# A hand-written order of all engines' work: another order, other PSUM banks and a pipeline of ten stages for eleven

## The chip, the cores and the metric
One Trainium2 chip, all 8 cores, one launch. Each core works on its own slice of the output (256 of 2048 tokens) but computes all that it needs from the shifted input, padded in front, so all cores run the same program with other data and never talk to each other. The metric is device time of the slowest core in microseconds; lower is better.

## The reference, cut to what matters
The input x is 2048 tokens of 128 values. Three residual parts follow each other:

```python
x = x + 0.5 * block(layernorm(x))          # block 0: six layers
x = x + attn(layernorm(x))                 # full causal attention, one head of 128
x = x + 0.5 * block(layernorm(x))          # block 1: the same six layers

# block, for each of 6 layers (16 heads of 64, window 32, hidden 341):
x = shift_tokens(x); q, k, v = split(x @ Wqkv)
q, k = rotary(l2norm(q) * qs), rotary(l2norm(k) * ks)
x = local_attention(q, k, v) @ Wo + x      # each window sees itself and the one before
x = (a * gelu(gate)) @ W2 + x              # a, gate = split(norm(shift_tokens(x)) @ W1 + b1)
```

All is in fp32. The kernel splits x and Wqkv into a rounded part and the rest and multiplies three of the four pairs.

## The kernel before
**Tiles.** A tile is 128 tokens. Block 0 runs all 16 tiles through six layers, 96 tile visits; block 1 only the last four (in its last three layers three), since only a core's own tokens are needed by then. Between them stands the full attention (`pe_causal`, `act_causal`, `dve_causal`), with a part called the seam that halves, adds and normalises block 0's result (`seam_half`, `seam_means`, `seam_centre`, `seam_square`, `seam_variance`, `seam_spreads`, `seam_scale`).

**A tile's way.** VectorE rounds x (`round_x`), GpSimd takes the rest (`rest_of_x`). TensorE projects q and k in four groups of 512 columns (`project_qk` 0 and 1 are q, 2 and 3 are k; three matmuls each, lines 335 to 337). ScalarE squares each (`squares`); VectorE sums the squares and multiplies by the cosine and sine tables (`sum_squares`, `cosine`, `sine`); GpSimd adds both (`rotate`), floors the sums, refines the roots that ScalarE guesses (`log_sums`, `first_guess`, `refine`) and normalises (`normalise_qk`). TensorE transposes (`transpose_q`, `transpose_k`, line 347), ScalarE places the result (`place_q`, `place_k`, and `halo` for the window before). `scores` (mask matmuls line 374, scores line 381, tiles of 64 rows and 32 columns of the array), `row_max`, `less_max`, `exponentials`, `sum_of_exp`, `inverse_sum`, `normalise_p`, `transpose_p`, `place_p`. `project_v` makes the values, `place_v` copies them, and SyncE's queue moves rows by DMA (`carry_v`, `move_v`). `p_times_v` (line 405, tiles of 64 columns), `place_o`, `project_out` (line 418), `add_attention`. Then the second half: `mean` (425), `less_mean`, `ln_squares`, `variance` (438; at a layer's first tile twelve bias matmuls, 435), `variance_eps`, `ln_root`, `spread` (444), `over_deviation`, `ffn_gate` and `ffn_up` (449), `gelu`, `hidden`, `ffn_down` (471), `add_ffn`.

In what follows V0 and V1 are the two halves of `project_v`; QK0 to QK3 the four parts of `project_qk`; Tq, Tk, Tp the transposes of q, k and P with their half; S0 and S1 the two halves of `scores` (S0 with the masks); values is `p_times_v`, out `project_out`, and gate, up and down the three feed-forward groups.

**What sets the order.** Each engine's queue is written out by hand in a `full_step` (block 0) and a `layer_step` (block 1). In block 0 every engine runs `full_step(s, at)` for s = 0, 1, ...; `at[k]` is the tile that entered k steps ago, so `run(at[5], scores, 0)` works on the tile of five steps back. The number of stages is `STAGES`. The engines' steps aren't tied to each other: each instruction waits for what it reads and for what it overwrites, by semaphores, and otherwise an engine goes on in its own order. So the letter k only orders work within an engine. `CHUNKS_AT` says at which steps of a layer the next layer's six chunks of Wqkv are rounded (VectorE, `round_weights`) and split (GpSimd, `split_weights`); `weights(s - 3, 0)` shifts that per engine.

**Banks.** All eight PSUM banks of 128x512 fp32 are handed out by number in `BANKS`, one set for block 0. `take_bank` makes TensorE wait until the last reader of that bank's last content is done:

```python
def take_bank(pe, b, *read):
    for s, value in bank_read[b]:
        pe.wait_ge(s, value)
    bank_read[b] = read
    return banks[b]
```

In the seam the banks are given by `SEAM_MEAN_BANKS`, `SEAM_VARIANCE_BANK` and `SEAM_SPREAD_BANKS`; the nine projections of the full attention (`JOBS`, kind, chunk, bank) follow the spreads on TensorE: spreads 0, 1, 2, jobs 0 (K, chunk 0, bank 2), 1 (V, chunk 0, bank 4) and 2 (bank 1), then spread 3. On VectorE the order is scaling of chunk 0, ten steps of `seam_late_roots`, scaling of chunks 1, 2 and 3.

In VectorE's step 0 of block 0, `dve_norm_scale` for chunks 1 to 3 (six operations) stands ahead of `round_x`; chunk 0 (two operations) was scaled before the block.

Of the kernel before, what the change touches and what calls it, by code (L numbers as in the profile page):

```python
# [28 lines left out]
P = 128  # L29
# [23 lines left out]
def bass_macaron(nc, x_t, keep, pad, real, w_qkv, w_o, w_1, w_2, vecs, qk_scales, trig, rebase, mask, ident, causal,  # L53
# [9 lines left out]
    with ctx:  # L63
# [91 lines left out]
        awvt, awproj = gate[:, 0, :], gate[:, 1, :]  # L155
# [84 lines left out]
        STAGES = 11  # L240
        LAYER_STAGES = 4
        CHUNKS_AT = {1 + k: (k,) for k in range(W_CHUNKS)}
# [3 lines left out]
        BANKS = [[Banks(qk=[0, 4, 7, 2], v=[1, 3], q=[6, 1], k=[5, 4], s=[5, 6], p=[2, 1], o=[0, 3], y=0, mean=7, var=7, spread=3, gate=1, up=5, down=3)],  # L246
# [80 lines left out]
        def pe_block(pe, blk):  # L327
# [147 lines left out]
            def full_step(s, at):  # L475
                if s == 4:
                    values_and_out(pe)
                run(at[5], scores, 0)
                run(at[5], transpose_q, 1)
                run(at[8], ffn_down)  # L480
                run(at[7], variance)
                if final(at[7]):
                    seam_means(pe, 2)
                run(at[3], project_qk, 0)
                run(at[5], transpose_k, 1)
                run(at[6], transpose_p, 1)
                run(at[3], project_qk, 2)
                run(at[6], transpose_p, 0)
                if final(at[6]):
                    seam_means(pe, 0)  # L490
                run(at[7], spread)
                if final(at[7]):
                    seam_variance(pe, 1)
                run(at[5], scores, 1)
                run(at[3], project_qk, 1)
                run(at[3], project_qk, 3)
                run(at[7], ffn_gate)
                run(at[6], p_times_v)
                if final(at[6]):
                    seam_means(pe, 1)  # L500
                run(at[5], project_v, 0)
                run(at[7], ffn_up)
                if final(at[7]):
                    seam_variance(pe, 2)
                run(at[4], transpose_q, 0)
                run(at[6], project_out)
                run(at[4], transpose_k, 0)
                run(at[5], project_v, 1)
                run(at[6], mean)
                if final(at[6]):  # L510
                    seam_variance(pe, 0)
# [108 lines left out]
        def act_block(act, blk):  # L620
# [102 lines left out]
            def full_step(s, at):  # L723
                if s == 2:
                    place_values_and_out(act)
                run(at[2], place_q, 1)
                run(at[0], squares, 0)
                run(at[2], place_k, 1)
                run(at[3], place_p, 1)
                run(at[3], place_p, 0)  # L730
                run(at[0], squares, 2)
                run(at[0], squares, 1)
                if final(at[4]):
                    seam_square(act, 2)
                run(at[4], gelu)
                run(at[1], halo)
                run(at[0], squares, 3)
                run(at[3], place_o)
# [3 lines left out]
                run(at[2], exponentials, 1)  # L742
# [3 lines left out]
                run(at[2], place_v, 0)  # L746
                run(at[2], place_v, 1)
                run(at[3], ln_squares)
                run(at[0], log_sums)
                run(at[0], first_guess)  # L750
# [145 lines left out]
        def dve_block(dve, blk):  # L896
# [117 lines left out]
            def full_step(s, at):  # L1014
                run(at[5], less_mean)
                run(at[2], cosine, 1)
                run(at[4], inverse_sum, 0)
                run(at[2], sine, 1)
                run(at[2], cosine, 3)
# [3 lines left out]
                run(at[2], sine, 3)  # L1023
                run(at[0], round_x)
                run(at[6], add_ffn)
                run(at[1], sum_squares, 0)
                weights(s - 3, 0)
                run(at[5], over_deviation)
                if final(at[5]):
                    seam_centre(dve, 2)  # L1030
                    seam_half(dve, 3)
                run(at[1], sine, 0)
                run(at[1], cosine, 0)
                run(at[3], row_max, 1)
                run(at[3], row_max, 0)
                run(at[1], sum_squares, 1)
                run(at[3], less_max, 0)
                run(at[3], less_max, 1)
                run(at[1], sum_squares, 2)
                run(at[1], cosine, 2)  # L1040
                run(at[1], sum_squares, 3)
                for p in range(3):
                    if final(at[p]):
                        seam_half(dve, p)
                if final(at[4]):
                    seam_centre(dve, 0)
                run(at[5], hidden)
                if final(at[5]):
                    seam_variance_eps(dve)
                run(at[1], sine, 2)  # L1050
                run(at[3], sum_of_exp, 1)
                if final(at[4]):
                    seam_centre(dve, 1)
                run(at[4], add_attention)
                run(at[3], inverse_sum, 1)
                run(at[3], sum_of_exp, 0)

            def layer_step(s, at):
# [93 lines left out]
                if s > 0:  # L1152
                    weights(s, 0)
# [995 lines left out]
```

## Time and profile before
| | |
|---|---|
| runs, us | 2082.4 (median), 2080.01, 2176.78 |
| profiled execution | 2080.67 us |
| its span, slowest core | 2078.9 us (cores 2069.0 to 2078.9) |
| TensorE, weight loads | 1971 us (95%), 1690 us (81%) busy |
| VectorE, ScalarE, GpSimd | 1782 (86%), 1670 (80%), 1730 us (83%) busy |
| first projection of block 0 | 35.7 us |
| block 0's last feed-forward add | 1579.1 us |
| block 1 | from about 1650 us |

Everything below is read on core 0, the slowest. Times are microseconds from the span's start; x16 behind a row means sixteen instructions. The engines' names in rows are PE (TensorE's matmuls), PEld (its weight loads), DVE (VectorE), ACT (ScalarE), POOL (GpSimd) and SP (SyncE). TensorE's matmuls overlap, and their ends are modelled; the distance from one group's start to the next one's is what a group takes.

### The profile page before, as it was taken

How to read it: one execution, taken by the hardware profiler on the slowest of the kernel's cores; microseconds unless marked ns; L12 is line 12 of the kernel's file. 1: busy time of each engine (PE TensorE's matmuls, PEld its weight loads, DVE VectorE, ACT ScalarE, POOL GpSimd, SP SyncE). 2: the span in 40 equal slices, each digit the busy share in tenths (PEclk: the TensorE clock that was granted, in tenths of full speed). 3: DMA queues.
4: the chain of work that ended last, by engine and by line, in shares of the span. 5: the costliest groups of instructions: out<-in, count | busy, mean ns of one | idle time of the engine just before them, and what ended most of it. 6: DMA issues, size and time to landing. Idle time of an engine off the chain costs nothing. (4 is left out here: it accounts for less than half of the span.)

```text
span 2078.9 us, 88244 instructions; the slowest of 8 cores (2069.0 to 2078.9 us)
## 1 busy us (share of the span) xinstructions
PE 1971.1 (95%) x32727; PEld 1690.1 (81%) x32727; DVE 1782.1 (86%) x4317; ACT 1670.3 (80%) x3210; POOL 1730.2 (83%) x2192
## 2 busy tenths in 40 slices
PE   4999999999999999999999999999999789987887
PEld 3788888888888888888888888888886567776776
DVE  6899899999999999999999999999984679777874
ACT  1799888988989988898898998888884368776774
POOL 4999888998889988899988998899971489877863
PEclk7999999999999999999999999999999999999998
DMA  6111212112121121211212112211211021121111
GB/s 169 38 41 44 73 49 58 44 51 71 41 70 42 44 75 45 62 43 50 72 41 71 41 43 81 55 46 42 73 41 29 1 61 54 43 81 58 49 47 27
DMA packets 69065, 112.51 MB, mean 54 GB/s; under 512 B 9914, under 2 KB 39362, under 8 KB 66979
## 3 DMA queue, kind: packets, MB, share of 16 engines
q1 hardware_dynamic: 68644, 106.86, 18.1%
q8 instruction: 268, 4.39, 0.9%
q14 instruction: 153, 1.25, 0.2%
HBM read 46.93 MB, written 0.13 MB: 23 GB/s over the span
## 5 line engine op out<-in xcount | busy, mean ns | idle before, releaser
L1221 POOL TENSOR_TENSOR qk<-raw,scratch 128x512 f32<-128x512 f32 x468 | 599.8, 1282 | 59.9 <-PE bank L347 42.4
L1260 POOL TENSOR_TENSOR qk<-qk,inv 128x512 f32<-128x512 f32 x468 | 480.0, 1048 | 0.2 <-POOL inv L1248 0.2
L628 ACT ACTIVATE scratch<-bank 128x512 f32<-128x512 f32 x468 | 268.0, 595 | 168.4 <-PE bank L337 152.4
L335 PE MATMUL bank<-w_hi,x_hi 128*128 128x512 f32 x702 | 336.0, 479 | 21.6 <-issue 7.5
L919 DVE TENSOR_TENSOR scratch<-bank,tab 128x256 f32<-128x256 f32 x936 | 345.2, 410 | 2.9 <-issue 0.6
L928 DVE TENSOR_REDUCE sums<-scratch 128x8 f32<-128x512 f32 x468 | 315.4, 676 | 15.9 <-ACT scratch L628 12.3
L909 DVE TENSOR_TENSOR raw<-bank,tab 128x512 f32<-128x512 f32 x468 | 317.0, 679 | 0.4 <-ACT scratch L628 0.3
L1266 POOL TENSOR_TENSOR scratch<-scratch,rinv 128x512 f32<-128x512 f32 x234 | 243.1, 1043 | 76.3 <-DVE rinv L951 47.2
L617 ACT ACT_TABLE_LOAD x230 | 295.1, 1283 | 6.6 <-issue 2.5
L347 PE MATMUL bank<-identf,qk 128*128 128x128 f32 x1872 | 285.7, 278 | 10.2 <-POOL qk L1260 5.2
L336 PE MATMUL bank<-w_lo,x_hi 128*128 128x512 f32 x702 | 283.0, 403 | 0.0
L686 ACT ACTIVATE pT<-bank 64x512 f32<-64x512 f32 x468 | 276.4, 591 | 7.9 <-PE bank L347 2.3
L337 PE MATMUL bank<-w_hi,x_lo 128*128 128x512 f32 x702 | 281.8, 401 | 0.0
L405 PE MATMUL bank<-pT,v_area 128*64 128x64 f32 x7488 | 249.8, 226 | 22.1 <-issue 11.3
L405 PEld LDWEIGHTS bank<-pT,v_area 128*64 128x64 f32 x7488 | 233.5, 140 | 42.2 <-issue 42.2
L347 PEld LDWEIGHTS bank<-identf,qk 128*128 128x128 f32 x1872 | 216.9, 142 | 38.5 <-issue 8.3
L418 PE MATMUL bank<-oT,wo 128*128 128x128 f32 x1872 | 229.4, 276 | 1.3 <-issue 1.0
L418 PEld LDWEIGHTS bank<-oT,wo 128*128 128x128 f32 x1872 | 219.7, 192 | 2.5 <-issue 1.1
L381 PEld LDWEIGHTS bank<-kT,qT 64*32 64x32 f32 x14976 | 163.9, 106 | 52.2 <-issue 50.8
L381 PE MATMUL bank<-kT,qT 64*32 64x64 f32 x14976 | 201.8, 225 | 4.3 <-issue 4.1
L449 PEld LDWEIGHTS bank<-fxn,w 128*128 128x128 f32 (+1 forms) x1404 | 183.1, 181 | 22.6 <-DVE fxn L989 4.0
L449 PE MATMUL bank<-fxn,w 128*128 128x128 f32 (+1 forms) x1404 | 196.1, 279 | 1.5 <-DVE fxn L989 1.4
(163 smaller groups left out, 3665.8 us busy)
## 6 DMA issues: line engine op xcount, KB each, us to landing
v_area<-v_area SPq DMA_DIRECT2D x234, 192.0 KB, 3.3
wraw<-w_qkv_dram SPq DMA_DIRECT2D x12, 1536.0 KB, 8.2
v_area<-v_area SPq DMA_DIRECT2D x105, 128.0 KB, 2.3
trig_sb<-trig_dram SPq DMA_DIRECT2D x96, 128.0 KB, 3.3
wo<-w_o_dram SPq DMA_DIRECT2D x12, 512.0 KB, 4.6
w<-w_dram SPq DMA_DIRECT2D x12, 341.0 KB
w<-w_dram SPq DMA_DIRECT2D x12, 128.0 KB
xm<-x_t_dram SPq DMA_DIRECT2D x1, 1024.0 KB, 5.7
```

The source lines that it names most:

```text
L335: nc.tensor.matmul(out[:, :], hi, w_part(w_hi, a.L, k), start=True, stop=False)
L347: last = nc.tensor.transpose(bank[:, j * P:(j + 1) * P], src[:, j * P:(j + 1) * P], identf[:, :])
L381: last = nc.tensor.matmul(out[i][place:place + WINDOW, j * P + u * 64:j * P + u * 64 + 64], qT[rows, pr, WINDOW * w:WINDOW * (w + 1)], kT[ ...
L405: last = nc.tensor.matmul(banks[d.bank.o[wl]][64 * i:64 * i + 64, pr * 64:(pr + 1) * 64], src[:, pr // PPH, first_col:first_col + DH], pT[ ...
L418: last = nc.tensor.matmul(bank[:, 0:TILE], wo[:, d.L % 2, pr, :], oT[:, pr, :], start=(pr == 0), stop=(pr == PAIRS - 1))
L449: last = nc.tensor.matmul(bank[0:n, k * TILE:(k + 1) * TILE], w1[:, f.L % 2, first_col + off:first_col + off + n], fxn[:, :], start=True, ...
L617: nc.scalar.preload_act_table_set(name)
L909: nc.vector.tensor_tensor(heads(cosp[:, i, :]), heads(banks[a.bank.qk[i]][:, :]), over_heads(tab[:, i // 2 * 2, :]), ALU.mult).then_inc(co ...
L919: last = nc.vector.tensor_tensor(heads(sinp[:, i, :])[:, :, o * half:(o + 1) * half], heads(banks[a.bank.qk[i]][:, :])[:, :, (1 - o) * hal ...
L928: nc.vector.tensor_reduce(ssq[:, i, :], heads(sq[:, i % 2, :]), AX_X, ALU.add).then_inc(ssq_done[i], 1)
L1221: nc.gpsimd.tensor_tensor(qk[:, i, :], cosp[:, i, :], sinp[:, i, :], ALU.add).then_inc(rope_done[i], 1)
L1260: nc.gpsimd.tensor_tensor(heads(qk[:, i, :]), heads(qk[:, i, :]), per_head(rnorm[:, i, :]), ALU.mult).then_inc(norm_done[i], 1)
```

## The change
The order of every engine's `full_step` is another, with other stage numbers; `STAGES` is 10; block 0's banks and the seam's are others; the chunks of the weights come three steps later in a layer on `CHUNKS_AT`, with other shifts. `values_and_out` takes bank 2 by number. `awvt` and `awproj` name their columns, `weights(s - 0, 0)` is written for `weights(s, 0)` and `FOR_SCORES` is computed in another way, all three with the same result. `layer_step` is otherwise unchanged on all engines, and so are all operations.

The new orders (the old ones are in the functions above):

```diff
-        STAGES = 11
+        STAGES = 10
-        CHUNKS_AT = {1 + k: (k,) for k in range(W_CHUNKS)}
+        CHUNKS_AT = {4 + k: (k,) for k in range(W_CHUNKS)}
-        BANKS = [[Banks(qk=[0, 4, 7, 2], v=[1, 3], q=[6, 1], k=[5, 4], s=[5, 6], p=[2, 1], o=[0, 3], y=0, mean=7, var=7, spread=3, gate=1, up=5, down=3)],
+        BANKS = [[Banks(qk=[1, 3, 7, 4], v=[2, 1], q=[3, 6], k=[0, 4], s=[5, 0], p=[6, 2], o=[6, 1], y=6, mean=1, var=0, spread=7, gate=7, up=5, down=2)],
...
+                run(at[6], project_v, 1)
+                run(at[5], transpose_q, 1)
+                run(at[3], project_qk, 1)
                 run(at[5], scores, 0)
+                run(at[5], transpose_k, 1)
+                run(at[3], project_qk, 0)
+                run(at[8], spread)
+                run(at[7], project_out)
+                run(at[8], ffn_gate)
+                run(at[6], transpose_p, 1)
+                run(at[5], scores, 1)
+                run(at[6], transpose_p, 0)
+                run(at[3], project_qk, 3)
+                run(at[7], mean)
+                run(at[3], project_qk, 2)
+                run(at[9], ffn_down)
+                run(at[6], p_times_v)
                 run(at[7], variance)
+                run(at[4], transpose_q, 0)
+                run(at[8], ffn_up)
                 run(at[5], project_v, 0)
                 run(at[4], transpose_k, 0)
...
+                run(at[3], place_v, 1)
+                run(at[3], place_v, 0)
+                run(at[1], log_sums)
                 run(at[2], place_q, 1)
+                run(at[1], first_guess)
+                run(at[0], squares, 1)
                 run(at[0], squares, 0)
                 run(at[2], place_k, 1)
+                run(at[5], gelu)
                 run(at[3], place_p, 1)
                 run(at[3], place_p, 0)
+                run(at[1], halo)
                 run(at[0], squares, 2)
+                run(at[4], ln_squares)
                 run(at[0], squares, 3)
+                run(at[2], exponentials, 1)
                 run(at[3], place_o)
                 run(at[2], exponentials, 0)
                 run(at[1], place_q, 0)
                 run(at[1], place_k, 0)
...
+                run(at[4], sum_of_exp, 1)
+                run(at[0], round_x)
+                run(at[4], inverse_sum, 1)
+                run(at[4], sum_of_exp, 0)
+                run(at[4], inverse_sum, 0)
+                run(at[6], over_deviation)
+                run(at[1], sum_squares, 1)
+                run(at[1], cosine, 1)
+                run(at[1], sine, 0)
+                run(at[5], add_attention)
+                run(at[1], sum_squares, 0)
+                run(at[1], cosine, 0)
+                run(at[3], row_max, 0)
+                run(at[3], row_max, 1)
                 run(at[5], less_mean)
+                run(at[3], less_max, 0)
+                run(at[1], sine, 1)
+                run(at[7], add_ffn)
+                run(at[3], less_max, 1)
+                run(at[1], cosine, 2)
                 run(at[5], variance_eps)
+                run(at[1], sum_squares, 3)
                 run(at[1], sum_squares, 2)
+                weights(s - 2, 0)
+                run(at[6], hidden)
                 run(at[1], sine, 2)
+                run(at[1], sine, 3)
+                run(at[1], cosine, 3)
...
+                run(at[0], rest_of_x)
+                run(at[2], normalise_qk, 0)
+                run(at[2], normalise_qk, 2)
+                run(at[2], normalise_qk, 1)
+                weights(s - 3, 0)
+                run(at[2], normalise_qk, 3)
+                run(at[5], ln_root)
+                run(at[1], rotate, 0)
+                run(at[1], floor_sums)
+                run(at[1], rotate, 1)
+                run(at[1], refine, 1)
+                run(at[0], tables)
+                run(at[3], normalise_p, 1)
+                run(at[3], normalise_p, 0)
+                run(at[1], refine, 2)
+                run(at[1], rotate, 3)
+                run(at[1], refine, 3)
+                run(at[1], rotate, 2)
+                run(at[1], refine, 4)
...
+                run(at[1], next_trig)
+                run(at[3], move_v, 1)
+                run(at[2], carry_v)
+                run(at[2], move_v, 0)
+                next_w(s - 4)
+                run(at[8], next_wo)
+                run(at[8], next_ffn)
...
-        SEAM_MEAN_BANKS, SEAM_VARIANCE_BANK, SEAM_SPREAD_BANKS = (4, 2, 4, 7, 5), 6, (2, 4, 0, 5)
+        SEAM_MEAN_BANKS, SEAM_VARIANCE_BANK, SEAM_SPREAD_BANKS = (3, 4, 3, 4, 5), 1, (3, 4, 2, 5)
```

## Rows read from the trace of the kernel before

**Rows 1.** Stretch, length, then busy time (instructions) of each engine, clock, DMA, GB/s

```profile
400.00:1200.00 800.00, 799.05 (x14053) 701.43 (x14052) 739.39 (x1807) 711.31 (x1372) 735.42 (x938) 1.00 0.19 54
```

**Rows 2.** TensorE's waits, 60 to 1540 us: sum, times, longest

```profile
PE bank L405 <- issue: 2.6, 3, 1.9
...
PE bank L425 <- DVE xB L957: 0.7, 2, 0.3
```

**Rows 3.** Order of time, TensorE: values products of tiles 1 and 92 (start, length)

```profile
90.96 2.09 PE L405 MATMUL bank<-pT,v_area 128*64 128x64 f32 x64
...
1525.57 2.08 PE L405 MATMUL bank<-pT,v_area 128*64 128x64 f32 x64
```

**Rows 4.** Order of time, TensorE, one step of block 0

```profile
815.54 0.82 PE L449 MATMUL bank<-fxn,w 128*128 128x128 f32 x6
816.29 2.09 PE L405 MATMUL bank<-pT,v_area 128*64 128x64 f32 x64
818.31 0.50 PE L335 MATMUL bank<-w_hi,x_hi 128*128 128x512 f32 x1
818.65 0.39 PE L336 MATMUL bank<-w_lo,x_hi 128*128 128x512 f32 x1
...
823.13 0.38 PE L425 MATMUL bank<-xB,mean_w 128*128 128x128 f32 x2
823.45 0.39 PE L374 MATMUL bank<-maskb,spreadb 64*128 64x512 bf16 x2
...
827.08 0.60 PE L347 MATMUL bank<-identf,scratch 128*128 128x128 f32 x4
827.44 0.48 PE L335 MATMUL bank<-w_hi,x_hi 128*128 128x512 f32 x1
827.76 0.40 PE L336 MATMUL bank<-w_lo,x_hi 128*128 128x512 f32 x1
...
831.15 0.82 PE L449 MATMUL bank<-fxn,w 128*128 128x128 f32 x6
```

**Rows 5.** Order of time, TensorE, borders that only block 1 has

```profile
1677.70 0.39 PE L337 MATMUL bank<-w_hi,x_lo 128*128 128x512 f32 x1
1678.02 0.86 PE L381 MATMUL bank<-kT,qT 64*32 64x64 f32 x64
...
1956.43 0.66 PE L347 MATMUL bank<-identf,qk 128*128 128x128 f32 x4
1956.85 0.48 PE L335 MATMUL bank<-w_hi,x_hi 128*128 128x512 f32 x1
```

**Rows 6.** Order of time, ScalarE, one step of block 0

```profile
819.77 1.28 ACT L617 ACT_TABLE_LOAD   x1
...
827.82 2.41 ACT L686 ACTIVATE pT<-bank 64x512 f32<-64x512 f32 x4
830.25 1.09 ACT L628 ACTIVATE scratch<-bank 128x512 f32<-128x512 f32 x2
```

**Rows 7.** DMA issues: count, KB each, us from issue to landing

```profile
v_area<-v_area SPq DMA_DIRECT2D x105, 128.0 KB, 2.3
```

**Rows 8.** Order of time, VectorE and TensorE, start of block 0

```profile
28.93 5.64 DVE L1525 TENSOR_TENSOR xA<-xT,bank 64x512 f32<-64x512 f32 x8 [1.21 <-PE bank L1494]
34.59 0.36 DVE L894 CAST x_hi<-xA 128x128 fp32r<-128x128 f32 x2
...
51.84 2.11 PE L347 MATMUL bank<-identf,qk 128*128 128x128 f32 x8 [4.09 <-POOL qk L1260]
```

**Rows 9.** Order of time, TensorE and VectorE, start of the full attention

```profile
1583.77 1.92 PE L1736 MATMUL bank<-xT,awq 128*128 128x512 f32 x2
...
1584.69 1.28 DVE L1623 TENSOR_TENSOR xT<-xT,bank 128x512 f32<-128x512 f32 x2
...
1585.51 0.77 PE L1733 MATMUL bank<-wvp,xT 128*128 128x128 f32 x2
```

More of the change, by code:

```diff
@@ L154, in bass_macaron @@
         wvp = sb("wvp", [P, P])
-        awvt, awproj = gate[:, 0, :], gate[:, 1, :]
+        awvt, awproj = gate[:, 0, 0:P], gate[:, 1, 0:P]
         on2 = fxh
@@ L483, in full_step @@
                     seam_means(pe, 2)
[L484 to L500, printed above, removed]
-                run(at[5], project_v, 0)
[L502 to L506, printed above, removed]
+                run(at[4], transpose_q, 0)
+                run(at[8], ffn_up)
+                if final(at[8]):
+                    seam_variance(pe, 2)
+                run(at[5], project_v, 0)
                 run(at[4], transpose_k, 0)
[L508 to L511, printed above, removed]
             def layer_step(s, at):
@@ L725, in full_step @@
                     place_values_and_out(act)
+                run(at[3], place_v, 1)
+                run(at[3], place_v, 0)
+                run(at[1], log_sums)
                 run(at[2], place_q, 1)
+                run(at[1], first_guess)
+                run(at[0], squares, 1)
                 run(at[0], squares, 0)
                 run(at[2], place_k, 1)
+                if final(at[5]):
+                    seam_square(act, 2)
+                run(at[5], gelu)
                 run(at[3], place_p, 1)
                 run(at[3], place_p, 0)
+                run(at[1], halo)
                 run(at[0], squares, 2)
[L732 to L736, printed above, removed]
+                run(at[4], ln_squares)
                 run(at[0], squares, 3)
+                run(at[2], exponentials, 1)
                 run(at[3], place_o)
@@ L1022, in full_step @@
                     dve_norm_scale(dve, range(1, CHUNKS))
[L1023 to L1038, printed above, removed]
-                run(at[1], sum_squares, 2)
[L1040 to L1048, printed above, removed]
+                run(at[1], sum_squares, 3)
+                run(at[1], sum_squares, 2)
+                weights(s - 2, 0)
+                run(at[6], hidden)
+                if final(at[6]):
                     seam_variance_eps(dve)
                 run(at[1], sine, 2)
[L1051 to L1056, printed above, removed]
+                run(at[1], sine, 3)
+                run(at[1], cosine, 3)
             def layer_step(s, at):
@@ L1165, in layer_step @@
                 if s > 0:
-                    weights(s, 3)
+                    weights(s - 0, 3)
                 run(at[0][0], sine, 1)
@@ L1627, in values_and_out @@
             pe.wait_ge(ld_causal, 3 * 16)
-            bank = take_bank(pe, BANKS[0][0].down, (wvp_placed, 2))
+            bank = take_bank(pe, 2, (wvp_placed, 2))
             nc.tensor.matmul(bank[:, 0:P], awvt, awproj, start=True, stop=True).then_inc(wvp_done, 1)
@@ L1632, in place_values_and_out @@
             act.wait_ge(wvp_done, 2)
[L1633 removed]
+            nc.scalar.activation(wvp[:, :], banks[2][:, 0:P], ACT.Copy).then_inc(wvp_placed, 1)
         def chunk(buf, j):
@@ L1651, in bass_macaron @@
         JOBS = [(K_, 0, 2), (V_, 0, 4), (K_, 1, 1), (K_, 2, 3), (V_, 1, 2), (K_, 3, 4), (Q_, 3, 1), (V_, 2, 2), (V_, 3, 3)]
-        FOR_SCORES = 1 + JOBS.index((Q_, 3, 1))
+        FOR_SCORES = 1 + [kind for kind, j, b in JOBS].index(Q_)
         FIRST_Q = TILES - QT
```

66 lines of the change are left out of this document (24 added, 42 removed).

## The prediction
> **What bounds the kernel now.** I read the busy times by stretch first [rows 1]: from 400 to 1200 us TensorE is busy 799 of 800 us, and VectorE 92%, ScalarE 89%, GpSimd 92%. A busy TensorE is modelled, so the second view is who waited for whom: between 60 and 1540 us TensorE's longest entry is 2.6 us, and its seven entries sum to 6.6 us [rows 2]. The third view is one step of block 0 in order of time, where the starts of consecutive groups give what each group really takes of TensorE: from one gate projection (815.54) to the next (831.15) is 15.61 us, and every start in between follows the one before it at that group's usual distance [rows 4]. Between the values products of tiles 1 and 92 lie 91 steps in 1434.6 us [rows 3]; nearly all are 15.6, and each layer's first tile adds 1.2 for its twelve bias matmuls. So block 0, 1540 of the span's 2079 us, goes at the rate at which TensorE issues. Nothing that another engine does earlier can shorten a step; only the borders between TensorE's groups, a new stall, and the two ends of the block can change the time.
>
> **TensorE's step, border by border.** The operations are the same, so I price only what a group costs more or less because of its neighbour [rows 4].
> Projections: a fp32 group of four transposes ahead of one takes 0.36 (827.08 to 827.44) and not 0.44, and the projection's first matmul 0.32 (827.44 to 827.76) and not the 0.23 it takes behind another projection. These cancel to 0.01. The old order has three such borders and one projection behind a projection, the new one six and none: +0.02.
> Leaving a group that uses part of the array: values or scores into a projection cost 0.34 for its first matmul (818.31 to 818.65), 0.11 over 0.23; scores into transposes 0.06, as the transposes ahead of a projection then take 0.42 and not 0.36 [rows 5]. Old: first scores into transposes, second scores into a projection, values into a projection, 0.28 together. New: both scores into transposes (0.12), values into variance. That last border is in no row; between 0 and 0.2, I take 0.07, near scores into transposes, since both go to a whole-array fp32 group. Sum 0.19, a saving of 0.09.
> Entering one: gate ahead of values takes 0.75 (815.54 to 816.29) against 0.66 elsewhere, mean ahead of the masks 0.32 (823.13 to 823.45) against 0.22, and I take the same 0.10 for spread ahead of scores: 0.28. New: projection into the masks (a projection's last matmul ahead of scores took 0.32 against 0.23 [rows 5]), transposes into scores, down into values, 0.09 to 0.10 each: 0.27, saving 0.01; their bound is 0 to 0.2 each.
> Together -0.08 us a step, 15.54 for 15.62; with the bounds -0.2 to +0.1. Over 91 steps: -7 us (-18 to +9).
> The Trainium skill, "TensorEngine Tiling (Array Packing)", section Key Properties, says that changing the tiling mode drains TensorE. Counted so, both orders have three such groups a step and the sum would be 0; the rows show that the exit's price depends on what follows.
>
> **Does the new order keep TensorE fed?** I laid TensorE's new groups end to end with these costs and counted for each input what must happen in between, with back-to-back starts of the rows as durations. Offsets within a step, us: V1 0, Tq1 0.8, QK1 1.1, S0 2.0, Tk1 3.1, QK0 3.5, spread 4.3, out 4.4, gate 6.2, Tp1 6.9, S1 7.4, Tp0 8.2, QK3 8.6, mean 9.4, QK2 9.6, down 10.3, values 11.1, variance 13.1, Tq0 13.4, up 13.8, V0 14.4, Tk0 15.2, end 15.54.
> ScalarE is the tightest loop. From the gate's end (6.9) it must do gelu 0.8, the four copies of P 2.43 (827.82 to 830.25 [rows 6]), halo 0.45, two squares and LN's square 1.4, a table load 1.28 [rows 6], exponentials 0.5 and the O copies 1.1: 7.9, plus 0.2 of latency and 0.1 of signal, 8.2 us. TensorE needs bank 1, which the O copies free, at V1, 8.65 us behind the gate. Slack 0.45. Behind V1 wait all of TensorE's queue. Other slacks, found in the same way: P copied before values 0.6; q placed before QK1 reuses bank 3 0.5; k placed before S0 0.9; VectorE's over_deviation before gate 1.0; cosines free bank 1 before mean 0.6; GpSimd's normalise_p before Tp1 1.2; norm before Tq0 about 2; rotate of the next tile waits for Tq1 about 1 us, inside GpSimd's 1.3 us of idle. The V carry by DMA is now asked for at the values' end (13.3) and lands 2.3 later [rows 7]; it must be in before V1's copy, about 0.9 later again. Of the queues' moved steps, the weights' splitting comes in GpSimd's steps 7 to 12 of a layer, when 15.2 of 15.54 us are filled, and SP's next weights wait for a split that is then long done: nothing. Near the old block's end, TensorE's mean waited twice for VectorE's add, 0.7 us in all [rows 2], because `seam_half` lies ahead of it; the new order gives that add 3.2 us between out and mean and not 1.2: -1 us.
>
> **Start of block 0.** Today VectorE's eight scaling operations, 28.93 to 34.57, go ahead of the first `round_x` (34.59) [rows 8], as it is late in step 0. The new order has `round_x` second, ahead of six of the eight: TensorE's first projection can start when the spreading is done, about 31.5, and VectorE's first sum of squares follows the scaling directly: about 3 us earlier. The first transposes come at about 48.6 for 51.84 [rows 8]. They and the third tile's projections no longer have scores between them: up to 3 us more, -3 to -6.
> **End of block 0.** On TensorE the path from a tile's first projection to its down is 6.6 steps for 5.0. So more is left behind the last projection: counted in groups, 3.8 us more behind the last Tq0, of which TensorE's idle at the end (3 of 43 us) and the last tile's latency chain hide part: +0 to +4, I take +2. With the start: -3 (-7 to +3).
> **Seam.** The first projection of the full attention (job 0) takes bank 2. Bank 2 was freed by the scaling of chunk 0; it now holds chunk 2's spread, whose scaling comes behind ten steps of roots. TensorE would start job 0 not at 1583.77 but when VectorE's pair of scalings (1584.69, 1.28 long) ends, 1586.0 [rows 9]. Job 1, which today waits for the first of that pair and starts at 1585.51, then starts at 1586.9: +1 us (0 to +1.5), and TensorE is full behind it, so it isn't given back. Block 1's order is unchanged line by line: 0.
>
> **Sum.** The profiled run took 2080.67 us, the span 2078.9, and the median shown is 2082.4. -7 - 1 - 3 + 1 = -10: 2080.67 - 10 = 2070.7, given as 2071. Bounds: -18 - 1 - 7 + 0 = -26 and +9 - 0 + 3 + 1.5 = +14.
>
> **Rivals.**
> Slower: the ScalarE loop doesn't close. If the O copies come 0.45 us later than I count, each further tenth is paid in every step; at 0.75 later it costs 0.3 x 91 = 27 us less the 10: 2098. For it: two table loads a step sit in this loop, and 14 of 15.5 us are filled. Against: the sum is made of measured starts. It decides from 0.45 us, and reaches 2% from about 0.55 a step.
> The change does nothing that counts: borders not in the rows eat the 0.09, start and seam cancel: 2079 to 2086.
> Larger gain: TensorE was not really full. The weight loads are busy 701 of 800 us [rows 1], 88%. If a third of that idle closed, 0.65 us a step, the time would be 2080 - 59 = 2021. Against it: the starts in the step leave no hole, and a fixed order repeats to 0.01 us.
> The Trainium skill, "Perfetto Trace Analysis", section Identifying the Most-Contended Engine, holds the busy share of the weight loads, not that of matmuls, to be the measure of TensorE's headroom. By it this rival would be the likely one; the starts of consecutive groups speak against it here.
>
> **How the numbers follow.** Forecast 0.70, slower loop 0.13, nothing 0.12, larger gain 0.05. The range takes in the forecast's bounds (2055 to 2095), where the second and third mostly lie too, and ends on the slow side at 2097; about 0.05 is left below and 0.10 above. 2% is 42 us, about what a measurement can tell from no change: faster by it only with the larger gain, 0.05; slower by it only if the loop misses by over a microsecond, 0.05; within it 0.90.
>
> **What would show it.** Distances between the values products of 15.5 to 15.6 (the step); TensorE's waits still under 10 us in block 0 (the feed), a bank wait ahead of V1 behind O copies if the loop fails; the first projection near 31.5 and first transposes near 48.6 (the start); job 0 at once behind the scaling of chunk 2 (the seam). I would be wrong most by a chain of short latencies that I counted too small, as every engine is filled to nine tenths.

## The result and the profile after

The changed kernel took 2099.11 us (median of 4 runs, 2096.36 to 2225.44), the kernel before, run beside it, 2082.77: ratio 1.0084, 95% interval 1.0069 to 1.0099. It is slower by some 17 us; forecast were 10 us less. The longest execution of each kernel (2225.44, and 2176.78 before) is one in which the cores of one die were granted a lower clock, and no ratio uses such executions.

The profiled execution of after has a span of 2098.3 us on its slowest core, core 4 (core 1 has the same). The answer to [rows 1] on that core, from 400 to 1200 us (length, busy time of TensorE, its weight loads, VectorE, ScalarE, GpSimd; clock, DMA share, GB/s), shows 7 us of holes where there was 1:

```profile
400.00:1200.00 800.00, 792.73 (x13920) 691.62 (x13910) 742.74 (x1791) 705.53 (x1359) 728.18 (x929) 1.00 0.19 54
```

The answer to [rows 2], TensorE's waits on core 4 from 90 to 1500 us (line, what it waited for, sum, times, longest), names them. The first is a wait of the values product for the DMA that moves V, and no row of before has it under this name:

```profile
PE bank L405 <- DMA v_area<-v_area: 12.4, 8, 3.5
PE bank L347 <- issue: 0.6, 2, 0.4
PE bank L405 <- issue: 0.4, 2, 0.2
```

On the other seven cores this wait sums to 8.0 to 14.8 us.

The order of time answers [rows 8] (first transposes), [rows 3] (values of tile 1) and [rows 9] (job 0, the scaling ahead of it, job 1):

```profile
49.15 0.67 PE L347 MATMUL bank<-identf,qk 128*128 128x128 f32 x4 [4.05 <-POOL qk L1263]
...
86.03 2.08 PE L405 MATMUL bank<-pT,v_area 128*64 128x64 f32 x64 [0.26 <-DVE fxc L965]
...
1602.12 1.28 DVE L1626 TENSOR_TENSOR xT<-xT,bank 128x512 f32<-128x512 f32 x2
...
1603.54 2.05 PE L1739 MATMUL bank<-xT,awq 128*128 128x512 f32 x2 [1.52 <-DVE xT L1626]
1605.38 1.91 PE L1736 MATMUL bank<-wvp,xT 128*128 128x128 f32 x8
```

With such starts the 20 us are placed. "Before" is its core 0, "after" its core 4, both the slowest; tiles are counted from 0.

| start of | before | after | after - before | new in this stretch |
|---|---|---|---|---|
| values, tile 1 | 90.96 | 86.03 | -4.9 | -4.9 |
| values, tile 90 | 1493.48 | 1497.12 | +3.6 | +8.6 |
| values, tile 95 (last) | 1564.89 | 1576.37 | +11.5 | +7.8 |
| job 0 | 1583.77 | 1603.54 | +19.8 | +8.3 |
| last values of block 1 | 2058.16 | 2077.60 | +19.4 | -0.3 |

The start gained what was forecast. The steps lost 9 us instead of gaining 7. From tile 90 to job 0 it lost 16 where +2 was forecast (end +2, seam +1, less 1 for the mean's waits). The last row is a sum of two: from job 0 to the first values of block 1 it takes 1.8 us more, and block 1 itself 2.1 less, which is within what the cores of the kernel before differ by there (373.9 to 378.9 us).

**The wait in the steps.** SyncE's issues ahead of the first of these waits, after on core 4 (start, length; L1418 moves a half of V, 192 KB, L1382 loads 1536 KB of the next layer's weights, L1398 a table), and TensorE's values ten us later:

```profile
233.20 0.51 SPq L1418 DMA_DIRECT2D v_area<-v_area  x1
233.76 0.97 SPq L1382 DMA_DIRECT2D wraw<-w_qkv_dram  x1
234.78 0.42 SPq L1398 DMA_DIRECT2D trig_sb<-trig_dram  x1
235.31 0.52 SPq L1418 DMA_DIRECT2D v_area<-v_area  x1
...
245.86 1.35 PE L405 MATMUL bank<-pT,v_area 128*64 128x64 f32 x39 [3.50 <-DMA v_area<-v_area]
```

And before, on core 0, where both halves (L1415, x2) go ahead of the load (L1379):

```profile
238.94 1.88 SPq L1415 DMA_DIRECT2D v_area<-v_area  x2
240.87 0.58 SPq L1379 DMA_DIRECT2D wraw<-w_qkv_dram  x1
```

The new order of SyncE moves half 0, issues the loads, and moves half 1 in its next step. By the trace's times from issue to landing, a weight load takes 8.3 us in the median and a half's move 2.7; the 2.3 of [rows 7] are the carry's. Here the load landed 9.4 us after its issue, at 243.1, the move issued behind it took 10.0, to 245.3, and the values started at 245.86. The Trainium skill, "DMA: Bandwidth & Descriptors", section Queues, rings and completion order, says that each DMA engine consumes its ring in order. The landings of this case agree: the move issued at 233.20, ahead of the load, took 2.6 us, and the one behind it 10.0.

**The end of block 0.** VectorE, then TensorE, on core 4 of after. `seam_half` (L1535) stands ahead of the second score subtraction (L940), and variance (L438) has S's bank 0, so it waits for that subtraction: 2.22, 2.17 and 0.79 us in three tiles.

```profile
1530.59 2.44 DVE L1535 SCALAR_TENSOR_TENSOR xm<-xA,xm 64x512 f32<-64x512 f32 x2
1533.05 0.69 DVE L940 TENSOR_TENSOR scratch<-bank,mx 128x512 f32<-128x512 f32 x1
...
1533.89 0.35 PE L438 MATMUL bank<-mean_w,fxsq 128*128 128x1 f32 x2 [2.22 <-DVE scratch L940]
```

Behind the last values the clock has a share as well. The columns are those of [rows 1]; the stretches run from the last values to job 0, after on core 4 and before on core 0:

```profile
1576.37:1603.54 27.17, 22.03 (x188) 18.57 (x189) 14.50 (x47) 6.88 (x15) 3.37 (x3) 0.86 0.15 40
1564.89:1583.77 18.88, 16.57 (x169) 14.10 (x168) 9.61 (x31) 7.56 (x16) 2.83 (x2) 0.99 0.21 58
```

From 1596 to 1608 us the granted clock of after is 0.50, the lower of TensorE's two levels (1.2 and 2.4 GHz); in the four us ahead of that TensorE was at work for 2.38. How much of the 8.3 us this is, no run isolates. In e12 below, the same stretch takes 24.0 to 24.2 us on the four cores granted 0.93 and 26.2 on the four granted 0.83 to 0.85.

**A border that differs by core.** A plain step takes 15.53 on the odd cores, forecast 15.54. But on the even cores most take 15.6, and one distance makes the difference: the first scores to Tk1 took 0.90 on core 4 of after (441.49 to 442.39) and 0.79 on its core 5:

```profile
441.17 0.39 PE L374 MATMUL bank<-maskb,spreadb 64*128 64x512 bf16 x2
441.49 0.97 PE L381 MATMUL bank<-kT,qT 64*32 64x64 f32 x64
442.39 0.66 PE L347 MATMUL bank<-identf,qk 128*128 128x128 f32 x4
```

```profile
436.54 0.39 PE L374 MATMUL bank<-maskb,spreadb 64*128 64x512 bf16 x2
436.86 0.86 PE L381 MATMUL bank<-kT,qT 64*32 64x64 f32 x64
437.65 0.66 PE L347 MATMUL bank<-identf,qk 128*128 128x128 f32 x4
```

From 300 to 1400 us it averages 0.88 on cores 0, 2, 4 and 6 and 0.80 to 0.82 on cores 1, 3, 5 and 7. Before it was 0.79 on all eight (scores into Tq1). The second scores take 0.79 on all cores of after too.

The time isn't lost between the groups, though. The weight loads of the 64 score matmuls themselves take 0.80 on core 4 and 0.70 on core 5:

```profile
441.49 0.80 PEld L381 LDWEIGHTS bank<-kT,qT 64*32 64x32 f32 x64 [0.23 <-issue]
436.86 0.70 PEld L381 LDWEIGHTS bank<-kT,qT 64*32 64x32 f32 x64 [0.23 <-issue]
```

From the start of the first score matmul to that of the last it is 0.71 to 0.78 us in the long groups and 0.64 in the short ones, and most of the difference lies among the last six; from the last one to Tk1 it is 0.15 in both. "The border" below is the whole distance, from the first scores to what follows.

### The profile page after: what moved, and what is told of

It reads as the page before. It is cut to its first block and busy times, and to the rows that moved or that the text cites. A ratio compares the mean times of both kernels' runs of the same rounds, so it can differ in the third digit from the quotient of the medians.

```text
span 2098.3 us, 88236 instructions; the slowest of 8 cores (2079.4 to 2098.3 us)
## 1 busy us (share of the span) xinstructions
PE 1975.0 (94%) x32727; PEld 1685.6 (80%) x32727; DVE 1800.3 (86%) x4317; ACT 1666.5 (79%) x3208; POOL 1729.5 (82%) x2192
## 5 line engine op out<-in xcount | busy, mean ns | idle before, releaser
L628 ACT ACTIVATE scratch<-bank 128x512 f32<-128x512 f32 x468 | 277.7, 596 | 179.9 <-PE bank L337 164.2
L919 DVE TENSOR_TENSOR scratch<-bank,tab 128x256 f32<-128x256 f32 x936 | 340.0, 412 | 0.5
L928 DVE TENSOR_REDUCE sums<-scratch 128x8 f32<-128x512 f32 x468 | 309.6, 680 | 11.1 <-ACT scratch L628 7.6
L347 PE MATMUL bank<-identf,qk 128*128 128x128 f32 x1872 | 288.8, 279 | 10.8 <-POOL qk L1263 5.9
L347 PEld LDWEIGHTS bank<-identf,qk 128*128 128x128 f32 x1872 | 222.8, 146 | 52.8 <-POOL qk L1263 9.9
L381 PE MATMUL bank<-kT,qT 64*32 64x64 f32 x14976 | 207.8, 224 | 5.0 <-issue 3.5
L381 PEld LDWEIGHTS bank<-kT,qT 64*32 64x32 f32 x14976 | 170.5, 105 | 52.1 <-issue 51.0
L449 PEld LDWEIGHTS bank<-fxn,w 128*128 128x128 f32 (+1 forms) x1404 | 170.7, 184 | 5.2 <-DVE fxn L989 3.3
```

The source lines that it names most:

```text
L347: last = nc.tensor.transpose(bank[:, j * P:(j + 1) * P], src[:, j * P:(j + 1) * P], identf[:, :])
L381: last = nc.tensor.matmul(out[i][place:place + WINDOW, j * P + u * 64:j * P + u * 64 + 64], qT[rows, pr, WINDOW * w:WINDOW * (w + 1)], kT[ ...
L449: last = nc.tensor.matmul(bank[0:n, k * TILE:(k + 1) * TILE], w1[:, f.L % 2, first_col + off:first_col + off + n], fxn[:, :], start=True, ...
L919: last = nc.vector.tensor_tensor(heads(sinp[:, i, :])[:, :, o * half:(o + 1) * half], heads(banks[a.bank.qk[i]][:, :])[:, :, (1 - o) * hal ...
L928: nc.vector.tensor_reduce(ssq[:, i, :], heads(sq[:, i % 2, :]), AX_X, ALU.add).then_inc(ssq_done[i], 1)
```

## The experiments

Ratios are to the kernel before on the same chip, with the 95% interval.

**e1, the loads behind V.**
```
-   move_v 1; carry_v; move_v 0; next_w(s - 4); next_wo; next_ffn
+   move_v 1; next_w(s - 5); next_wo; next_ffn; carry_v; move_v 0
```


> The changed kernel with one edit in SyncE's order: the loads of the next layer's weights are issued one step later and behind the move of V's second half, ahead of the carry and the move of the first half, so that no load stands between the two halves of a tile. Theory L (loads ahead of V): in the changed kernel nine values groups waited for a DMA of V, 13.5 us on core 4 and 8.0 to 16.0 on the others, each time behind a weight load; here all nine waits are gone, a step of the plain kind everywhere, and the time falls from 2099 to about 2086 (ratio to the kernel before 1.002). Rival P (the pipeline): with ten stages the V copy is simply asked for sooner than it lands, whatever stands in the queue; then the waits stay at 8 us or more and the time within 3 us of 2099. Rival O (overlap): the waits go but what they covered comes out elsewhere, under 5 us gained.

Measured 2086.61, ratio 1.0032 (1.0021 to 1.0044): theory L. Core 0 (the slowest), TensorE's waits from 90 to 1500 us, and SyncE's issues at the same place:

```profile
PE bank L347 <- issue: 0.2, 1, 0.2
PE bank L405 <- issue: 0.2, 1, 0.2
```

```profile
231.79 0.51 SPq L1418 DMA_DIRECT2D v_area<-v_area  x1
232.35 1.05 SPq L1398 DMA_DIRECT2D trig_sb<-trig_dram  x1
233.50 0.51 SPq L1418 DMA_DIRECT2D v_area<-v_area  x1
234.06 0.58 SPq L1382 DMA_DIRECT2D wraw<-w_qkv_dram  x1
```

What is left of the steps: values 1 to 90 take 1396.3 us on core 0, before 1402.5; the forecast's -7 would be 1395.5. Cores 5 and 7 take 1390.6 and 1390.0 (before 1402.1 and 1399.5): they have the short border and besides hardly any wait of the values, of which the kernel before had 2.6 us [rows 2]. Cores 1 and 3 have the short border too, but 3.9 and 3.6 us of such waits left, and take 1395.5 and 1393.9. So the loads were the steps' loss; that e1 is still slower than the kernel before comes from the end of block 0, which is as in the changed kernel, and on core 0 from 5 us more in block 1 (383.3 for 377.9; on core 5 it took 371.2, at a granted clock of 0.98 for core 0's 0.96).

**e4, the same order put into the kernel before.**
```
-   next_trig; carry_v; move_v 0; move_v 1; next_w(s - 10)
+   next_trig; move_v 1 (of the tile before); carry_v; move_v 0; next_w(s - 10)
```


> The kernel before with one edit in SyncE's order: the move of V's second half stands in the next step, behind the loads of the next layer's weights, as in the changed kernel; all else is the kernel before. Theory L: the values groups now wait for a DMA of V some nine times as in the changed kernel, 8 to 16 us in all, and the time rises from 2083 to 2091 to 2098 (ratio 1.004 to 1.007). Rival P: in the old order the values group comes later behind V's copy, the second half still lands in time, no waits for V and a time within 2 us of 2083.

Measured 2116.99, ratio 1.017 (1.0155 to 1.0185), more than expected. Core 7's waits from 90 to 1500 us:

```profile
PE bank L405 <- issue: 27.3, 10, 3.9
```

The mechanism works alone in the old pipeline (the profile calls the releaser "issue" here; the first of these moves landed 9.8 us after its issue, at 251.0, and the values started at 251.5). Much of the rest of the 34 us is the clock. In nine of the ten the values group behind the wait took 3.3 to 3.7 us for 2.09, 12.8 us in all by their starts; with the 27.3 that is about the 39.9 us by which values 1 to 90 take longer than on core 7 of the kernel before. The stretches of the first one (core 7, columns as in [rows 1]) show TensorE at work for 1.15 of 5 us and then a granted clock of 0.72, between its levels of 2.4 and 1.2 GHz:

```profile
247.00:252.00 5.00, 1.15 (x16) 0.95 (x16) 4.04 (x7) 3.07 (x7) 4.23 (x5) 0.88 0.41 157
252.00:256.00 4.00, 4.00 (x69) 3.80 (x65) 0.00 (x0) 1.12 (x3) 0.00 (x0) 0.72 0.02 5
```

The clock doesn't fall behind every such hole. On core 1 of e4 the group was as long in two of the ten. In the changed kernel the 3.50 us of core 4 had no such price: the clock stayed at 1.00 and the group behind took its usual 2.0 us to the next one's start.

```profile
242.00:246.00 4.00, 0.50 (x8) 0.34 (x8) 2.53 (x6) 3.19 (x5) 2.93 (x3) 1.00 0.23 77
246.00:250.00 4.00, 4.00 (x80) 3.75 (x80) 1.70 (x5) 2.01 (x4) 1.34 (x2) 1.00 0.15 33
```

**e2, the half steps of the seam.**
```
     less_mean; less_max 0; sine 1; add_ffn
-    seam_half 0, 1, 2
     less_max 1; cosine 2; variance_eps; sum_squares 3; sum_squares 2
+    seam_half 0, 1, 2
```


> The changed kernel with one edit in VectorE's order: in the last tiles' steps the half steps of the seam's first three chunks stand behind the score subtraction, the second cosine and the square sums instead of ahead of them. Theory H: TensorE's variance waited 2.22, 2.17 and 0.79 us for the second subtraction, because the half step stood ahead of it and both use bank 0; here these waits are under 0.3 us each, last values to last residual add falls from 20.0 us by 4 to 5, and the time from 2099 to about 2094 (ratio 1.006). Rival C (the chain of the last tiles): the end of the block hangs on the chain values, output, mean, variance, gate, down of the last tile and the extra step in it, so the waits go but last values to last add stays at 19 us or more and the time within 2 us of 2099. Rival S: the half steps come later and the seam's means or centres wait for them, time 2099 to 2102.

Measured 2096.50, ratio 1.0075 (1.0054 to 1.0096), too near to 1.0084 to tell. The trace tells: on core 0 the variance has no wait left, and values 90 to 95 take 72.9 us for 77.3 on core 0 of the changed kernel (before 71.4). The wait was worth 4.4. But last values to last add stays at 20.3 (before 14.9): theory H for the wait, C for the rest, and job 0 then waits longer, 2.4 us:

```profile
PE bank L1739 <- DVE xT L1626: 2.4, 1, 2.4
PE bank L405 <- ACT pT L686: 1.6, 3, 0.6
```

**e3, Tk1's waits ahead of the scores.**
```
+   wait norm 3, cosine 3, sine 3
    scores 0
-   wait norm 3, cosine 3, sine 3
    transpose_k 1
```


> The changed kernel with one edit in TensorE's order: the three semaphore waits of Tk1 (norm 3, cosine 3, sine 3) stand ahead of the scores' mask group instead of between the last score and Tk1. Theory W: TensorE's queue gets only a little ahead in the burst of short score matmuls, and three waits behind it, one more than stood there before, cost the 0.08 to 0.12 us by which the border from the scores to Tk1 is longer than 0.79 in most steps; here it is 0.79 or less in all steps, the mask's border does not grow, and the time falls by 0.1 x about 70 steps, 6 to 8 us, to about 2092 (ratio 1.0045). Rival A: the gap belongs to the operations (banks, the kind of matmul before and after), then it stays at 0.86 to 0.92 in most steps and the time at 2099. Rival M: the wait moves, the border comes down and the mask's grows by as much, time at 2099; if cosine 3 is the last to arrive there, 2100 to 2106.

Measured 2140.01, ratio 1.0289 (1.0275 to 1.0304): far off every theory. The border fell to 0.80 on core 0, but cosine 3, the end of VectorE's step, comes only just ahead of the mask, and where VectorE also splits weights it comes later. Core 0, waits from 90 to 1500 us, and one of them:

```profile
PE bank L379 <- DVE raw L915: 44.1, 36, 1.5
```

```profile
387.72 0.39 PE L379 MATMUL bank<-maskb,spreadb 64*128 64x512 bf16 x2 [1.33 <-DVE raw L915]
388.04 0.86 PE L386 MATMUL bank<-kT,qT 64*32 64x64 f32 x64
388.83 0.44 PE L347 MATMUL bank<-identf,qk 128*128 128x128 f32 x2
```

So the changed order has a slack that my count had not: cosine 3 ends 1.2 us ahead of Tk1 in a plain step and 0.1 to 0.9 us ahead in a layer's weight steps (changed kernel, core 4), where Tk1 did wait for it at times (0.1 to 0.4).

**e5, Tk1 in bank 2; e6, one wait less.** Both on top of e1.
```
e5:  - k=[0, 4]                 + k=[0, 2]
e6:  + wait norm 3 ; scores 0   - wait norm 3 ; transpose_k 1
```


> The changed kernel with the loads of e1 and one more edit: Tk1's bank is 2 instead of 4. Bank 4 is last read by cosine 3 and sine 3, the end of VectorE's step; bank 2 by the copy of V0, long done, so Tk1 waits for two semaphores (the kind that stood behind the first scores before) and never for cosine 3. Theory W (the waits behind the burst of scores): the border from the first scores to Tk1, 0.86 to 0.92 in most steps on cores 0, 2, 4 and 6 and 0.79 on the odd cores, is 0.79 on all, and the slowest core gains 0.1 x about 65 steps and 0.1 to 0.3 in two steps of a layer, so 7 to 9 us: from e1's 2086.6 to about 2079 (ratio to the kernel before 0.9995). Rival A (the operations themselves, or something else that the even cores have): the border stays at 0.87 to 0.91 there, only the true waits for cosine 3 go, time 2085. Rival T: Tp1, which now needs Tk1's copy gone from bank 2, waits for ScalarE, time 2088 to 2095.

> The changed kernel with the loads of e1 and the wait for norm 3 alone put ahead of the scores' mask group (it has long come by then); the waits for cosine 3 and sine 3 stay behind the scores. If the number of waits behind the burst makes the border from the first scores to Tk1 long (theory W by count), two are left and the border is 0.79 on the even cores too, time from e1's 2086.6 to about 2080. If it is the two semaphores of VectorE that came only about one us before (theory R, recent), the border stays at 0.87 to 0.91 and the time at 2086 to 2087.

Measured: e5 2083.87, 1.0014 (1.0002 to 1.0025); e6 2084.91, 1.0015 (0.9997 to 1.0033). The border's mean on the even cores is 0.86 in e5 and 0.87 in e6 (e1: 0.87): neither bank nor number of waits, so W by count is refuted. That no wait at all behind the scores would help isn't refuted by them: e3, with none there, has 0.80, but its scores also start later. The trace points elsewhere, as the time is lost ahead of the last score. e5 removes the true waits for cosine 3.

**e7, the start alone, in the kernel before.**
```
+   round_x
    if s == 0: dve_norm_scale(dve, range(1, CHUNKS))
    sine 3
-   round_x
```
`round_x` moves in every step, but only step 0 has the scaling.


> The kernel before with one edit: in VectorE's step 0 the rounding of the first tile stands ahead of the scaling of the other three chunks, as in the changed kernel. By the forecast's term for the start the first projection comes 3 to 5 us sooner, and with a step that is bound by TensorE alone the whole run keeps it: 2083 to 2079 (ratio 0.998 to 0.9985). Rival: the second and third tile then wait for their scaling and TensorE stands there for the same time, so the values of the second tile come as before (90.96) and the time is 2083.

Measured 2077.36, ratio 0.9986 (0.996 to 1.0012). The interval holds 1. By the traces of the slowest cores, values of tile 1 start at 86.36 for 90.96 and those of tile 90 at 1489.01 for 1493.48. The cores differ by 2.5 us at tile 1 in the kernel before; in the median of all eight it is 2.8 us sooner at tile 1 and 4.0 at tile 90. The gain stays through the block.

**e8, all of it; e12, without the last tile's edit.**
```
e12: e1 + e2 + e5, and SEAM_SPREAD_BANKS (3, 4, 2, 5) -> (2, 4, 3, 5)
e8:  e12, and seam_centre 2, seam_half 3, seam_square 2, seam_variance 2
     behind hidden, gelu and down of the last tile
```


> The changed kernel with every edit that should help: e1's loads, e5's bank 2 for Tk1, e2's half steps behind the second subtraction, the spreads of the seam in banks 2, 4, 3, 5 (so that job 0 no longer waits for chunk 2's scaling), and in the last tile's steps the third centre, its square and its variance behind the last tile's hidden product and down projection, not ahead of them. Sum from 2099: loads -12.5, Tk1 -7, half steps -4.5, last tile's chain -2, seam -1: 2072 (ratio 0.995, 0.993 to 0.997). If the terms of the last tiles don't add (the chain of the last tile sets the end), 2076. If Tk1's border has another cause, 2079.

> e8 without its last edit: the third centre, its square and its variance stand where the changed kernel has them, ahead of the last tile's hidden product. In e8's trace the last add came 19.4 us behind the last values, as against 20.0, since the epsilon add ahead of it now waited, and the root of the seam was the same 21 us behind; so the edit should be worth nothing: the first job 25 to 26 us behind the last values as in e8, time 2074 to 2076 (ratio 0.997). If it is worth the 2 us by which the hidden product came sooner, 2077.

Measured: e8 2074.68, 0.9971 (0.9959 to 0.9984); e12 2075.92, 0.9975 (0.9965 to 0.9985). Both are 0.3% below the kernel before, with intervals that exclude 1; e8 is 2.7 us above the sum that I expected. The start alone gave the old kernel 0.9986 (e7), so of the rest of the new order, mended, little is left: on the slowest core the steps are 9 us shorter, and from the last values to job 0 it takes 25.3 us for 18.9. The wait ahead of job 0 is gone (e8, core 3: 1578.63, no wait). The last tile's edit moved the hidden product but not the root, whose wait follows it; it is worth nothing measurable.

**e9 to e11, what stands beside the border.** Each is e12 with one exchange.
```
e9:  TensorE   transpose_k 1 ; project_qk 0   ->  project_qk 0 ; transpose_k 1
e10: VectorE   round_x ; inverse_sum 1        ->  inverse_sum 1 ; round_x
e11: GpSimd    refine 1 ; tables              ->  tables ; refine 1
```


> e8 without its last edit (loads, Tk1 in bank 2, half steps, spread banks), and QK0 ahead of Tk1 in TensorE's order, so that a projection and not a turn stands behind the first scores. If the long border on the even cores belongs to a turn behind scores at this place, the scores to QK0 take 0.79 on all cores, and with 0.03 more for the new borders around Tk1 the slowest core gains about 5 us on e8's 2074.7: 2070 (ratio 0.995). If it belongs to the place (what the other engines do at that moment), the border is 0.86 to 0.91 on the even cores again and the time 2075 to 2078.

> As e9 but with TensorE's order of e8, and in VectorE's order the reciprocal of sum 1 ahead of the rounding of x, so that nothing of VectorE ends in the 0.1 us ahead of Tk1 where the reciprocal ended in every long step. If that end is what lengthens the border, it is 0.79 on the even cores and the time 2068 to 2070; if not, 0.86 to 0.91 and 2075.

> As e10 but with VectorE's order of e8, and in GpSimd's order the tables ahead of the first refinement, so that behind rotation 1 no short operation starts within 0.2 us ahead of Tk1. If GpSimd's operation there is what lengthens the border, it is 0.79 on the even cores and the time 2068 to 2070 (the refinement 0.8 us later is not waited for); if not, 0.86 to 0.91 and 2075.

Measured: e9 2080.70, 0.9993 (0.9983 to 1.0002); e10 2078.64, 0.9982 (0.9972 to 0.9992); of e11 only two executions can be compared, 2076.75 and 2076.89, and there is no ratio. e9 is slower than either of its theories: a step takes 15.59 for 15.53 on core 5, as the scores now stand ahead of a projection (its first matmul 0.34) and Tk1 no longer does (0.44 for 0.41). The border's mean on the even cores is 0.87 in all three, on the odd ones 0.79. Not the operation behind the scores, nor the reciprocal, nor the refinement.

**e13 and e14, what stands ahead of it.** Again e12 with one exchange.
```
e13: transpose_q 1 ; project_qk 1 ; scores 0  ->  project_qk 1 ; transpose_q 1 ; scores 0
e14: transpose_q 1 ; project_qk 1 ; scores 0  ->  transpose_q 1 ; scores 0 ; project_qk 1
```


> e12 with Tq1 and QK1 exchanged in TensorE's order, so that a turn and not a projection stands ahead of the mask and the first scores. If what TensorE did just ahead of the scores lengthens the border, it is 0.79 on the even cores and the time 2069 to 2071 (from e12's 2075.9); if the place in the step does, 0.86 to 0.91 and 2075 to 2077.

> e12 with QK1 behind the first scores instead of ahead of them: the scores start 1.1 us sooner against the other engines' work, and QK1 comes about 1.1 us later. If the border hangs on the moment (what the others do while the scores end), it is 0.79 on the even cores and the time 2069 to 2071, unless ScalarE, whose squares wait for QK1, becomes late by it: then TensorE waits ahead of V1 or Tq1 and the time is 2078 or more. If the border hangs on the scores' own run, it is 0.86 to 0.91 wherever they stand, and the time 2075 to 2077.

Measured: e13 2072.99, ratio 0.996 (0.9945 to 0.9975), border 0.85 on cores 0 and 2. e14 2074.98, ratio 0.9968 (0.9954 to 0.9981), border 0.79 on cores 0, 3 and 6 alike; its step is 15.58 everywhere, since its other borders cost 0.05. With the scores 1.1 us sooner against the other engines the long border is gone; with a turn ahead of them at the old moment it stays. So it isn't the group just ahead or just behind. It hangs on the moment or on the projection close ahead; that e3 has the short border too, with its scores later, speaks for the moment, but shows it no more than e14 does. What makes the last scores of the group late, and why only on even cores, is open.

## Why the prediction was wrong

**The feed, "nothing" for SP's next weights: the step that failed.** I checked whether the load would have to wait, not who is queued behind it. In the prediction's words, SP's next weights "wait for a split that is then long done: nothing". The move of V's second half stands behind that load in the new order. It cost 12.4 us of waits up to 1500 us on core 4; e1 took 10.8 us off the whole by its ratio and 12.5 by the medians, e4 put the loss into the old kernel. That is more than the whole gain that was forecast.

**The step, -0.08: right where the first scores aren't held up.** The sum of the borders is 15.53, forecast 15.54. That it fits to 0.01 is in part luck, as the terms did not all hold. Values into variance was taken at 0.07: the variance takes 0.24 for the 0.14 that it took ahead of a projection, and a group ahead of a projection takes 0.08 less anyway (0.36 for 0.44 [rows 4]), so 0.02 is left. Other borders, within 0.05 each, gave that back. On the odd cores of e1 a plain step held. On the even ones the first scores gave 0.06 to 0.09 back, a price that was in no row, since the old order had it nowhere; it is some 6 us between core 0 and core 5 of e1. The time is the slowest core's, but that isn't always an even one: block 1 differs among cores by up to 12 us in e1, and the slowest core of e8 and of e14 is core 3. So what the border cost the time isn't shown: e14, without it, is at a ratio of 0.9968, e12, with it, at 0.9975, and their intervals overlap.

**The price of the tiling, and how full TensorE was.** The odd cores' 15.53 for 15.62, with as many changes of tiling in a step as before, says that a change's price depends on the follower. By the Trainium skill, "TensorEngine Tiling (Array Packing)", Key Properties, a change of tiling mode drains TensorE; counted as one price for each, the sum would have been 0. In e1 on core 5 the weight loads are busy for 696 of 800 us, fewer than before, and TensorE still had no hole. The Trainium skill, "Perfetto Trace Analysis", Identifying the Most-Contended Engine, judges its headroom by them, beside the share of peak that the matmuls reach. The starts were the right measure here, and the rival "larger gain" was rightly small.

**The seam's half steps: a sign that was wrong.** I took `seam_half`'s new place for 1 us of gain, from the mean's wait of before. That wait did go, but variance had moved to a bank whose reader now stood behind the half step: +5.2 in three tiles. e2 took that wait away and 4.4 us with it. Counting a bank's reader in the plain step (slack enough) doesn't do for the last steps, where VectorE has 2.4 us more ahead of it.

**End of block 0: +2 taken, about +5 measured.** Last values to last add takes 20.0 for 14.9. What makes it so is read from the order and not shown by a run: on TensorE the last tile's up stands behind the down of the tile ahead, and on VectorE its hidden product behind that tile's add and the seam's third centre and half step. e8's edit shows that moving the third centre and half step alone brings about 1 us there (19.4, in e12 20.3 to 20.7) and nothing that the time shows.

**Start: right.** First projection at 31.91 (forecast 31.5), first transposes 49.15 (48.6), -4.9 at tile 1 (bounds -3 to -6), -4.3 in the median of the cores; e7 shows its main part alone.

**Seam: mechanism right.** Job 0 stands right behind the scaling of chunk 2, with 1.52 us of wait for a forecast of +1, and more behind it: the third job took 1.92 us where it had taken 1.02, at a granted clock of 0.50, a cost that the prediction had nowhere. With the banks exchanged the wait is gone.

**The rivals.** The ScalarE loop closed: no wait ahead of V1. The loss came by another way. The range's slow end, 2097, was the forecast's own bound of +14, 2095, and 2 us more toward that rival; neither had a term for the queue of the loads.

## What to carry to other kernels

When an order of issues changes, ask of every large load not only when it may go but which small transfer is queued behind it and who waits for that. Check each reused bank in the first and last steps too, with what only those steps have. Count a small systematic gain per step on every core: here half of them did not have it, and the ends of the block took back what the steps gave.

## What the runs showed of the hardware

Cores of one chip with the same program and no wait differ in one group: from the first of 64 small score matmuls to what follows them it is 0.79 us on the odd cores and 0.86 to 0.91 in most steps on the even ones. It is so at one place of the step only and not in e14, and the time is lost ahead of the last of the 64. A move of 192 KB behind a load of 1536 KB on the same queue landed 10.0 us after its issue, ahead of it 2.6. And a hole of 2 to 4 us in TensorE can cost more than itself: on core 7 of e4 the group behind it took 3.3 to 3.7 us for 2.09 in nine of ten cases, on core 1 in two of ten, and behind the 3.50 us of the changed kernel it took its usual time.
